# One decoder layer in fp32: a new order of work on three engines inside the self attention

**Profiler page.** How to read it: one execution, slowest core, us unless ns; L and a number is a source line. 1 busy time by engine, 2 the same in 40 slices (tenths; PEclk the granted TensorE clock), 3 DMA queues, 4 the chain that set the end, 5 groups by cost and what they waited for, 6 DMA issues and landing times. The chain is left out here.

```text
span 2914.7 us, 43042 instructions
## 1 busy us (share of the span) xinstructions
PE 2637.0 (90%) x15344; PEld 1747.3 (60%) x15344; DVE 1856.9 (64%) x2680; ACT 1241.3 (43%) x2216; POOL 305.1 (10%) x465
## 2 busy tenths in 40 slices
PE   7989999999999997688989989898989689999999
PEld 5666666666666664444545545454555278888887
DVE  5776667676666764566877787877777363333332
ACT  4454444444444533245555455555555232222221
POOL 1111212121111111101010000001010000000000
PEclk8999999999999998799999999999999899999999
DMA  3111111111111111311111111111111230010000
GB/s 120 30 52 41 48 45 45 44 45 44 45 45 45 45 30 37 123 44 34 55 55 62 44 51 44 51 44 47 47 47 27 78 117 29 29 33 29 32 33 19
DMA packets 62726, 140.93 MB, mean 48 GB/s; under 512 B 9352, under 2 KB 10376, under 8 KB 57480
## 3 DMA queue, kind: packets, MB, share of 16 engines
q1 hardware_dynamic: 62592, 138.97, 16.1%
HBM read 71.05 MB, written 25.17 MB: 33 GB/s over the span
## 5 line engine op out<-in xcount | busy, mean ns | idle before, releaser
L1802 DVE TENSOR_REDUCE xa_negmax<-xa_p_query 128x1 f32<-128x512 f32 x512 | 343.1, 687 | 177.0 <-PE xa_p_query L1462 171.3
L1647 ACT ACTIVATE xa_prob<-xa_p_key,xa_m_scale 128x512 f32<-128x512 f32 x512 | 335.6, 686 | 186.4 <-PE xa_p_key L1448 180.8
L904 DVE TENSOR_REDUCE sa_negmax<-sa_p_query 128x1 f32<-128x384 f32 (+3 forms) x384 | 226.7, 599 | 219.0 <-PE sa_p_query L487 218.0
L1448 PE MATMUL xa_p_key<-xa_qs,xa_ks 98*128 98x512 f32 x512 | 208.3, 438 | 51.4 <-ACT xa_prob L1647 48.5
L1462 PE MATMUL xa_p_query<-xa_ks,xa_qs 97*128 97x512 f32 x512 | 227.4, 449 | 29.2 <-DVE xa_negmax L1802 26.3
L1462 PEld LDWEIGHTS xa_p_query<-xa_ks,xa_qs 97*128 97x128 f32 x512 | 97.2, 191 | 188.0 <-DVE xa_negmax L1802 146.1
L2232 DVE SCALAR_TENSOR_TENSOR ff_h<-ff_pu,ff_silu 128x512 f32<-128x512 f32 x96 | 66.4, 691 | 210.0 <-ACT ff_silu L2154 209.7
L1448 PEld LDWEIGHTS xa_p_key<-xa_qs,xa_ks 98*128 98x128 f32 x512 | 96.1, 194 | 152.7 <-ACT xa_prob L1647 126.2
L2154 ACT ACTIVATE ff_silu<-ff_pg 128x512 f32<-128x512 f32 x96 | 57.3, 597 | 293.5 <-PE ff_pu L2104 293.5
L479 PE MATMUL sa_p_query<-sa_ks,sa_qs 96*128 96x256 f32 (+2 forms) x512 | 167.7, 371 | 5.9 <-issue 2.2
L461 PE MATMUL sa_p_key<-sa_qs,sa_ks 97*128 97x256 f32 (+2 forms) x512 | 139.0, 363 | 18.2 <-ACT sa_prob_even L759 11.3
(11 more groups left out here) (225 smaller groups left out, 5800.9 us busy)
## 6 DMA issues: line engine op xcount, KB each, us to landing
sa_rows<-in_x SPq DMA_DIRECT2D x8, 1024.0 KB, 6.7
sa_qs<-sa_qs SPq DMA_DIRECT2D x32, 256.0 KB, 2.9
sa_ks<-sa_ks SPq DMA_DIRECT2D x32, 256.0 KB, 2.9
sa_res<-in_x SPq DMA_DIRECT2D x8, 1024.0 KB, 5.4
x<-sa_res SPq DMA_DIRECT2D x32, 256.0 KB, 3.3
xa_rows<-x SPq DMA_DIRECT2D x8, 1024.0 KB, 5.6
xa_v_next<-in_ctx SPq DMA_DIRECT2D x8, 1024.0 KB, 5.4
xa_qs<-xa_qs SPq DMA_DIRECT2D x32, 256.0 KB, 2.9
```

Source lines behind the costliest of these rows:

```text
L904: dve.tensor_reduce(dst, src, AX_X, ALU.max, negate=True).then_inc(s["max_made"], 1)
L1448: pe.matmul(p_key[:, n % 2, :], ks[0:ROWS, slot, h, kt * P:(kt + 1) * P], qs[0:ROWS, slot, h, :], start=True, stop=True).then_inc(s["key_s ...
L1647: act.activation(prob[:, n % P_RING, :], p_key[:, n % 2, :], ACT.Exp, scale=m_scale[:, 0:1]).then_inc(s["exp_made"], 1)
L1802: dve.tensor_reduce(negmax[:, h, qt:qt + 1], p_query[:, n % 2, :], AX_X, ALU.max, negate=True)\
```

**Starting point.**

| what | before |
|---|---|
| median of three runs | 2921.04 us |
| the profiled execution | 2916.41 us, span 2914.7 us |
| TensorE matmul busy | 2637.0 us, 90% of the span |
| VectorE busy | 1856.9 us, 64% |
| ScalarE busy | 1241.3 us, 43% |
| TensorE clock granted, 200 to 1010 us | 0.99 to 1.00 |
| TensorE matmul busy, 200 to 1010 us | 746.1 us of 810 us |

**Computes.**

```python
q, k, v = heads(x @ Wq + bq), heads(x @ Wk + bk), heads(x)
y_ar = softmax(causal(q @ k.T * scale)) @ v
e  = v[1:] - y_ar[:-1]
qa = -leaky_relu(-q[1:] * scale, 0.02)
ka = sigmoid((x[:-1] @ w_k2.T + b_k2) * scale * 0.02)
y_ma = tril(qa @ ka.T) @ e                     # no softmax
out = y_ar @ w_proj.T + b_proj + y_ma @ w_proj.T + b_proj
```

**Modification.** TensorE issues the near products of heads 0 and 1 ahead of the first values, and not after key scores 6 and 7 and query score 0. ScalarE keeps the keys between the second and the third high part of the queries, and not after the fourth. VectorE takes the first row maximum after the first two masks; the moments (in group 1) and the normalisation of the next element (in group 2) stand between those masks and that maximum.

```diff
--- before.py
+++ after.py
@@ -626,11 +626,11 @@
                             turn_y(*prev, at)
                         key_scores(b, g, 4)
                         key_scores(b, g, 5)
+                        near_of(0, 1)
                         values(b, g, 0)
                         key_scores(b, g, 6)
                         key_scores(b, g, 7)
                         q_next(0)
-                        near_of(0, 1)
                         q_next(1)
                         if some:
                             far_products(*prev, at)
@@ -797,8 +797,9 @@
                         keep_max(b, g)
                         if after:
                             keep_q(*next_)
-                            high_q(*next_, 0, 1, 2, 3)
+                            high_q(*next_, 0, 1)
                             keep_k(*next_)
+                            high_q(*next_, 2, 3)
                         exps(0, 1)
                         if some:
                             keep_ka(*prev, at)
@@ -1004,10 +1005,12 @@
                             low_k(*next_)
                         if some:
                             make_e(*prev, at)
-                        maxima(0)
                         mask(0, 1)
                         if g == 1 and not last:
                             moments(b + 1)
+                        if g == 2 and not last:
+                            normalise(b + 1)
+                        maxima(0)
                         maxima(1)
                         if g == 1 and not last:
                             dve.wait_ge(s["ln_stats"], TT * (b + 2))
@@ -1016,8 +1019,6 @@
                             variances(b + 1)
                         mask(2, 3)
                         maxima(3)
-                        if g == 2 and not last:
-                            normalise(b + 1)
                         maxima(4)
                         maxima(5)
                         fill(0)
```

**After the run.** New time over old: 1.0283, so slower.

The changed kernel takes 2999.51 us (median of four runs, 2995.86 to 3004.66) against 2921.02 us for the kernel before: ratio 1.0283, 95% interval 1.0263 to 1.0304. It is 78 us slower. The last turned maximum of the self attention starts at 1203.1 us of the span and not at 1120.6 us, 82.5 us later, and the span grew by 82.8 us: the whole loss lies in the self attention.

What follows compares the result with a forecast made beforehand. TensorE was taken to set the pace, held by ScalarE. Over about 30 groups, 30 x (0.57 + 0.12) = 20.7 us lost, 7.3 us won, 1 to 2 us at the edges: about +12 us, so 2933 us, range 2921 to 2941 us.

Steps and rivals of the forecast that it cites:

- The sum of the waits: Over about 30 groups of the self attention, 20.7 us lost, 7.3 us won, 1 to 2 us at the edges: about +12 us.
- The keys: ScalarE idles about 0.57 us for the last k matmul; TensorE waits at key scores 4 and 5: 0.57 us lost a group.
- The near products: They wait for k2's bank, about 0.5 us more; far products lose their 0.32 us wait: net 0.1 to 0.2 us lost a group.
- The normalisation: VectorE's earlier normalisation takes away the wait of the turned rows, 7.3 us in all.
- The strongest way to the other side: ScalarE not idle at keys, bank free in time; far-product and row waits go: about 2904 us; chance of over 0.2% faster 0.10.

**Why the prediction was wrong.**

The prediction said 2933 us; measured were 2999.5 us. The direction was right and the size was not: the sum held the waits, but priced the work behind them at the full clock.

**The main cause.** In each group TensorE now waits 1.2 to 1.8 us ahead of key score 4 and about 1.5 us ahead of the near products, with two key scores between. Its granted clock then falls: in the group that starts at 568.83 us it goes from 1.00 to 0.50, that is from 2.4 to 1.2 GHz, for about 6.8 us, in which the near products take 2.08 us (1.16 before) and the first values, the products with the even exponentials, 1.94 us (1.06 before). TensorE's busy time rose by 56.9 us for the same number of matmuls. Ten added matmuls per group inside those two waits, with a result that the first values overwrite, held the clock at 1.00 and brought the kernel from 2999.5 to 2937.0 us. (The 6.8 us are an estimate from four stretches of 2 us with a mean clock of 0.73, 0.50, 0.50 and 0.56: at half clock for 0.54, 1, 1 and 0.88 of each. In some groups it is about half as long.) So about 62 of the 78 us are the clock, and about 17 us are the longer waits.

The Trainium skill, on the page "TensorE: Matmul & The Clock Gate", in the section "What's actually happening", says that a gate passes pulses at half or full rate according to how busy the array has lately been; the trace agrees, with 1.00 before the waits and 0.50 behind them.

**The sum of the waits.** The prediction added up 0.57 us for the keys and 0.12 us for the near products over 30 groups, 20.7 us, and took off 7.3 us for the normalisation and little more: about 12 us lost. This nearly stood up when the clock was held: the kernel with matmuls in the waits is 17 us above the one before. From the turned maximum (the start of a group) to the second values (the products with the odd exponentials) one and the same group took 16.21 us before (529.93 to 546.14), takes 17.13 us with the clock held (539.53 to 556.66), and 19.59 us in the changed kernel (568.83 to 588.42). Of the 0.92 us that this group loses with the clock held, 0.26 us are a wait that the prediction did not have, that of the second values for GpSimd to cut their causal triangle (8.1 us in all in the changed kernel, 0.9 before); the 0.66 us that remain stand against the 0.69 us of the forecast.

**The keys.** The prediction had ScalarE, which now keeps the keys two high parts earlier, idle there for 0.57 us because the projection of k is not yet done. That was right: 0.51 us measured, with 0.04 us and not 0.1 us from the last matmul to ScalarE's start. That TensorE would wait at key score 4 in place of the k2 projection was right too: 18.8 us ahead of the k2 projections went and 41.4 us came ahead of the key scores. That this costs 0.57 us a group, 17 us in all, was wrong: with the keys moved and nothing else the kernel took 2957.0 us, 37 us above the one before, and the clock stood at 0.50 behind the wait.

**The near products.** The prediction had them wait for the bank that the Tanh pass on ScalarE frees, and the far products no longer wait for the mask. Both are so: the near products wait 40.7 us for the bank in all, and the 10.1 us of the far products are gone. The price put on it, a net loss of 0.1 to 0.2 us a group, is the step that failed most: near products and VectorE's order together, with the keys where they were, took the kernel to 2961.6 us, 42 us above the one before, where the two terms of the sum gave a gain of 3.7 us. The net sum of waits looked small because one wait grew while others went, but the clock fell behind the wait that grew, which no sum of waits holds.

**The normalisation.** That VectorE's earlier normalisation takes away the 7.3 us for which the turned rows waited was right as a mechanism: with VectorE's new order alone that wait fell to nothing, and the kernel took 2914.9 us against 2919.6 us, a ratio of 0.9982 (0.9963 to 1.0000, so that the gain in time is barely shown).

**The strongest way to the other side** asked that ScalarE does not idle at the keys and that the bank is free when TensorE comes to the near products. Neither held: ScalarE idled 0.51 us, and TensorE waited 1.48 us for the bank.

**What to carry to other kernels.**

When a reorder gathers several short waits of TensorE into fewer and longer ones, read the granted clock of the stretch behind them, in stretches of a few microseconds: here the average over the kernel only went from 0.969 to 0.940, for a fall that cost more than the waits. Ahead of moving work to an earlier place, follow each buffer that it needs to the instruction that frees it: near products that fill a wait on paper made a longer one, since their bank came free 0.47 us later than the work that they displaced could start. Where a wait can't be shortened, a few matmuls whose result is overwritten held the clock here, and as an experiment they separate the price of a wait from the price of the clock.

**What the runs showed of the hardware that was not expected.**

The clock fell although no wait was longer than 1.84 us in the steady part of the self attention. In the group of the changed kernel that starts at 568.83 us it fell at about 578.9 us, when TensorE had waited 1.80 us and worked for 0.5 us, before the wait of 1.48 us began; three waits of 0.79, 0.33 and 0.77 us in the same part of that group before the change left it at 1.00. It is not the same in each group: with the keys put back, one group that had waited 1.47 us for its near products ran them in 1.16 us and its first values in 1.06 us, as at a clock of 1.00, and the next showed a clock of 0.61 and 0.54 in the stretches of 2 us behind its wait. What decides between the two is not shown. The slow stretch is also longer than the waits beside it: some 3.3 us of waiting in the group from 568.83 us, and a clock below 1.00 in each stretch from 578 to 586 us.
